# A state-space mixer between two expert layers: an instruction order of its own for even and odd turns on every engine

### What does this kernel compute?

```python
x = x + 0.5 * ffn(layernorm(x))        # 8192 tokens, 128 wide, 8 experts, top tokens of each expert
x = x + mixer_layer(layernorm(x))      # the change is here: 8 sequences of 1024 tokens
x = x + 0.5 * ffn(layernorm(x))

def mixer_layer(x):
    h = x + mixer(rmsnorm(x, norm1_w))
    hn = rmsnorm(h, norm2_w)
    return h + silu(hn @ gate_w.T) * (hn @ up_w.T) @ down_w.T

def mixer(x):                          # 4 heads of 64, 16 states
    z, xBC, dt_raw = split(x @ in_proj_w.T)
    u, Bm, Cm = split(silu(conv_b + causal_conv4(xBC)))
    Bm, Cm = Bm / (norm(Bm) + EPS), Cm / (norm(Cm) + EPS)
    dt, A = softplus(dt_raw + dt_bias), exp(A_log)
    # for each step t, head and state, from w = ys = 0:
    #   S  = 1 / (1 + dt^2 * A)
    #   w  = S * (w - dt * A * ys + dt * B * u)
    #   ys = ys + dt * w
    #   o  = sum over states of ys * C
    return (o + D * u) * silu(z) @ out_proj_w.T
```

### Which lines change?

Every engine gets one order for even turns and one for odd ones. The norm of h is taken by halves of the sequence. `act_a` is cut into quarters that stand between the gates; `act_bc` becomes a plain copy with the Silu of both sequences applied later; `xs` stands ahead of `hx` on GpSimd, and `hx` waits for the last gated product. `pe_inc` and `pe_y` are cut into halves with a wide product between. The first wave's filling stage on ScalarE is reordered in the same manner (not shown).

```diff
         def dve_dt(dve, ch, q):
...
             dve.tensor_scalar(theta[:], dt[:], sqA[:, 0:1], THETA_MIN, ALU.mult, ALU.max).then_inc(S["dt_ready"], 1)
+
+        def dve_under(dve, q):
             on(dve, "dt_ready", q + 1)
             dve.tensor_scalar(soft[:], theta[:], 1.0, None, ALU.min).then_inc(S["min_ready"], 1)
...
-        def dve_hs(dve, ch, b):
-            on(dve, "sd2_ready", b + 1)
-            ch.link(dve, dve.reciprocal(rh[:], sd2[:]))
-            for half in range(2):
-                for t in range(tiles_of[half].start, tiles_of[half].stop):
-                    last = dve.tensor_scalar(hs[:, t, :], h[:, t, :], rh[:, t:t + 1], None, ALU.mult)
-                last.then_inc(S["hs_ready"], 1)
+        def dve_hs(dve, ch, half, b):
+            its = tiles_of[half]
+            on(dve, "sd2_ready", 2 * b + half + 1)
+            ch.link(dve, dve.reciprocal(rh[:, its], sd2[:, its]))
+            for t in range(its.start, its.stop):
+                last = dve.tensor_scalar(hs[:, t, :], h[:, t, :], rh[:, t:t + 1], None, ALU.mult)
+            last.then_inc(S["hs_ready"], 1)
...
+        def dve_back_norm(dve, ch, back):
+            dve_yz(dve, 0, back)
+            dve_yz(dve, 1, back)
+            dve_h(dve, 0, back)
+            dve_squares(dve, 0, back)
+            dve_h(dve, 1, back)
+            dve_hs(dve, ch, 0, back)
+            dve_squares(dve, 1, back)
+            dve_hs(dve, ch, 1, back)
...
+        def dve_even(dve, ch, pre, conv, A, back):
...
+            dve_mask(dve, back)
+            dve_inc(dve, back)
...
+                dve_dt(dve, ch, A)
+            dve_state(dve, back)
...
+                dve_under(dve, A)
...
+                dve_conv(dve, 0, conv)
...
+                dve_over(dve, A)
+                dve_decay(dve, ch, A)
+            dve_back_norm(dve, ch, back)
...
+                dve_rstd(dve, ch, pre)
...
+                dve_phase(dve, ch, A)
...
+                dve_tap(dve, 1, 1, conv)
+            dve_gu(dve, 0, 0, back)
...
+            dve_gu(dve, 1, 0, back)
...
+                dve_moments(dve, ch, pre + 1)
+            dve_gu(dve, 1, 1, back)
...
+                dve_turns(dve, ch, A)
+            dve_gu(dve, 1, 2, back)
...
+                dve_norms(dve, ch, A)
+                dve_bcn(dve, ch, A)
+            dve_out(dve, back)
+
+        def dve_odd(dve, ch, pre, conv, B, back):
...
+                dve_cx(dve, B)
+            dve_inc(dve, back)
             dve_state(dve, back)
...
                 dve_wave_X(dve, ch, B)
...
                 dve_conv(dve, 0, conv)
...
+                dve_wave_Y(dve, ch, B)
+            dve_back_norm(dve, ch, back)
...
                 dve_rstd(dve, ch, pre)
...
                 dve_x(dve, B)
+            dve_gu(dve, 0, 0, back)
...
-            act.activation(bc_raw[:, at:at + 2 * ST, :], psF[:, 0:ST * HROWS].rearrange("p (g n) -> p g n", n=STATES), ACT.Silu) \
-               .then_inc(S["bc_ready"], 1)
+            act.copy(bc_raw[:, at:at + 2 * ST, :], psF[:, 0:ST * HROWS].rearrange("p (g n) -> p g n", n=STATES)) \
+               .then_inc(S["bc_read"], 1)
+
+        def act_silu_bc(act, q):
+            on(act, "bc_read", 2 * q + 2)
+            act.activation(bc_raw[:], bc_raw[:], ACT.Silu).then_inc(S["bc_ready"], 1)
...
+        def act_back_norm(act, A, pre, back):
...
+                act_sd(act, pre)
...
+                act_taps(act, 2 * A)
+            act_squares(act, 0, back)
+            act_h(act, 0, back)
+            act_squares(act, 1, back)
...
+                act_bc(act, 2 * A)
+            act_h(act, 1, back)
+            act.preload_act_table_set("silu_and_others")
+            act_hnT(act, 0, back)
+            act_hnT(act, 1, back)
...
             act_gate(act, 0, 1, back)
...
+                act_a(act, 0, pre)
             act_gate(act, 0, 2, back)
...
+        def pe_even(pe, pre, conv, A, back):
+
+            pe_tokens(pe, back)
...
+                pe_dt(pe, A)
+            pe_scores(pe, back)
+            pe_inc(pe, 0, back)
...
+                pe_u(pe, 0, conv, [("step_ready", 2 * conv * (TAPS - 1)), ("raw_ready", A + 1 if A is not None else 0)])
+            pe_inc(pe, 1, back)
+            pe_z(pe, 1, back)
+            pe_y(pe, 0, back)
+            pe_z(pe, 0, back)
+            pe_y(pe, 1, back)
+            pe_carried(pe, back)
...
+                pe_u(pe, 1, conv, [("step_ready", (2 * conv + 1) * (TAPS - 1)), ("bc_read", 2 * A + 1 if A is not None else 0)])
+            pe_end(pe, pre, A, back)
+
+        def pe_odd(pe, pre, conv, B, back):
...
+            pe_scores(pe, back)
+            pe_inc(pe, 0, back)
...
+                pe_rep(pe, 1, "crep_done", B)
+            pe_inc(pe, 1, back)
+            pe_z(pe, 1, back)
...
+                pe_u(pe, 0, conv, [("cx_ready", B + 1)])
+            pe_y(pe, 0, back)
+            pe_z(pe, 0, back)
+            pe_y(pe, 1, back)
+            pe_carried(pe, back)
...
         def pool_hx(pool, b):
             pool.wait_ge(x_loaded[b % 2], START + (b // 2) * 16 + 16)
-            on(pool, "hs_ready", 2 * b + 2)
+            on(pool, "gu_ready", 6 * b + 6)
```

More of the change, by code:

```diff
@@ L935, in dve_fill @@
             dve_dt(dve, ch, 0)
+            dve_under(dve, 0)
             dve_over(dve, 0)
@@ L995, in dve_turn @@
             dve_gu(dve, 1, 0, back)
+            if pre is not None and pre + 1 < BATCH:
+                dve_moments(dve, ch, pre + 1)
+            dve_gu(dve, 1, 1, back)
+            if A is not None:
+                dve_turns(dve, ch, A)
+            dve_gu(dve, 1, 2, back)
+            if A is not None:
+                dve_norms(dve, ch, A)
+                dve_bcn(dve, ch, A)
+            dve_out(dve, back)
+        def dve_odd(dve, ch, pre, conv, B, back):
+            dve_utok(dve, back)
+            if B is not None:
+                dve_bd(dve, B)
+            dve_mask(dve, back)
+            if B is not None:
+                dve_cx(dve, B)
+            dve_inc(dve, back)
+            dve_state(dve, back)
+            if B is not None:
+                dve_wave_X(dve, ch, B)
+            if conv is not None:
+                dve_conv(dve, 0, conv)
+            if B is not None:
+                dve_wave_Y(dve, ch, B)
+            dve_back_norm(dve, ch, back)
+            if pre is not None:
+                dve_rstd(dve, ch, pre)
+            if B is not None:
+                dve_x(dve, B)
+            dve_gu(dve, 0, 0, back)
+            if conv is not None:
+                dve_tap(dve, 1, 1, conv)
+            dve_gu(dve, 0, 1, back)
+            if conv is not None:
+                dve_tap(dve, 1, 2, conv)
+            dve_gu(dve, 0, 2, back)
+            if conv is not None:
+                dve_tap(dve, 1, 3, conv)
+            dve_gu(dve, 1, 0, back)
             dve_gu(dve, 1, 1, back)
             dve_gu(dve, 1, 2, back)
[L998 to L1004, removed]
             if pre is not None and pre + 1 < BATCH:
                 dve_moments(dve, ch, pre + 1)
+            dve_out(dve, back)
         def act_sd(act, b):
@@ L1124, in act_squares, with act_h @@
             act.activation(hs[:, tiles_of[half], :], h[:, tiles_of[half], :], ACT.Square).then_inc(S["sq_ready"], 1)
-        def act_h(act, b):
-            on(act, "ss_ready", 2 * b + 2)
-            act.activation(sd2[:], ss[:], ACT.Sqrt, bias=c["rms_eps"], scale=1.0 / P).then_inc(S["sd2_ready"], 1)
+        def act_h(act, half, b):
+            its = tiles_of[half]
+            on(act, "ss_ready", 2 * b + half + 1)
+            act.activation(sd2[:, its], ss[:, its], ACT.Sqrt, bias=c["rms_eps"], scale=1.0 / P).then_inc(S["sd2_ready"], 1)
         def act_hnT(act, half, b):
@@ L1143, in act_fill @@
             act_sd(act, 0)
-            act_a(act, 0)
+            for quarter in range(4):
+                act_a(act, quarter, 0)
             act_sd(act, 1)
+            for quarter in range(4):
+                act_a(act, quarter, 1)
+            act.preload_act_table_set("natural_log_exp_and_others")
             act_xnT(act, 0)
-            act_a(act, 1)
             act_xnT(act, 1)
-            act.preload_act_table_set("natural_log_exp_and_others")
             act_soft(act, ch, 0)
@@ L1159, in act_fill @@
             act_sd(act, 2)
-            act_a(act, 2)
             act.preload_act_table_set("natural_log_exp_and_others")
             act_decay(act, 0)
+            for quarter in range(4):
+                act_a(act, quarter, 2)
             act_xnT(act, 2)
@@ L1171, in act_fill, with act_even @@
             act_sd(act, 3)
-            act_a(act, 3)
+            for quarter in range(4):
+                act_a(act, quarter, 3)
             act_xnT(act, 3)
-        def act_turn(act, ch, pre, conv, A, B, back):
-            act.preload_act_table_set("natural_log_exp_and_others")
+        def act_back_norm(act, A, pre, back):
+            if pre is not None:
+                act_sd(act, pre)
+            if A is not None:
+                act_taps(act, 2 * A)
```

(143 more changed lines are left out.)

42 lines of the change are left out of this document (13 added, 29 removed).

### Where does the old version spend its time?

One profiled execution on the slowest core, in us unless ns is written; L12 is line 12 of the kernel. 1 busy time (PEld: TensorE's weight loads), 2 busy tenths in 40 slices (PEclk: granted clock), 3 DMA queues, 4 the chain that ended last, 5 costly groups with the idle time before them and its releaser, 6 DMA issues. The chain is left out here.

```text
span 1416.0 us, 24539 instructions
## 1 busy us (share of the span) xinstructions
PE 948.7 (67%) x10136; PEld 703.6 (50%) x10136; DVE 724.8 (51%) x1533; ACT 475.2 (34%) x623; POOL 436.3 (31%) x298
## 2 busy tenths in 40 slices
PE   4712778887134387878887888778739215987973
PEld 4612556655112265645574656455529214665652
DVE  6577442221236467667676766554346676333310
ACT  2100122222164564547554754434312001222230
POOL 0000688887412101020012000200000004688885
PEclk9999998898655588898989999889765555898997
DMA  7430133343310111021111210220034601333332
GB/s 218 135 52 34 32 73 55 58 74 43 81 39 2 30 32 37 12 45 49 29 34 30 56 23 18 48 44 17 1 104 142 133 0 56 51 59 72 58 59 29
DMA packets 114553, 76.52 MB, mean 54 GB/s; under 512 B 26128, under 2 KB 109072, under 8 KB 114320
## 3 DMA queue, kind: packets, MB, share of 16 engines
q1 hardware_dynamic: 58864, 48.78, 13.0%
q0 software_dynamic: 22528, 17.32, 9.6%
q10 hardware_dynamic: 33056, 8.91, 3.2%
HBM read 44.97 MB, written 29.88 MB: 53 GB/s over the span
## 5 line engine op out<-in xcount | busy, mean ns | idle before, releaser
L508 POOL DMA_INDIRECT f_e_rows<-normed,f_e_idx x128 | 144.9, 1132 | 198.2 <-DVE f_e_idx L472 160.4
L550 ACT ACTIVATE f_e_hid<-f_e_psH,f_e_we 128x512 f32<-128x512 f32 x128 | 87.9, 687 | 229.8 <-PE f_e_psH L582 227.5
L480 DVE TENSOR_TENSOR f_e_res<-f_e_psO,f_e_we 128x512 f32<-128x512 f32 x32 | 22.1, 692 | 264.7 <-PE f_e_psO L592 264.7
L592 PE MATMUL f_e_psO<-f_e_we,f_e_hid 128*128 128x128 f32 x1024 | 139.0, 301 | 5.7 <-ACT f_e_hid L550 5.6
L582 PE MATMUL f_e_psH<-f_e_rowsT,f_e_we 128*128 128x512 f32 x256 | 140.1, 682 | 1.4 <-ACT f_e_rowsT L543 1.3
L592 PEld LDWEIGHTS f_e_psO<-f_e_we,f_e_hid 128*128 128x128 f32 x1024 | 135.5, 217 | 10.7 <-ACT f_e_hid L550 10.7
L521 POOL DMA_INDIRECT out<-f_e_res,f_e_idx x64 | 104.5, 1633 | 28.1 <-issue 19.0
L521 POOL DMA_INDIRECT x<-f_e_res,f_e_idx x64 | 103.8, 1622 | 28.0 <-issue 18.3
L1486 POOL TENSOR_TENSOR m_xin<-m_xin,m_h 128x1024 f32<-128x1024 f32 x8 | 19.6, 2453 | 241.2 <-DVE m_hs L911 241.2
L582 PEld LDWEIGHTS f_e_psH<-f_e_rowsT,f_e_we 128*128 128x128 f32 x256 | 49.8, 214 | 68.4 <-ACT f_e_hid L550 42.4
L561 PE MATMUL f_e_psL<-f_e_ids,f_e_hot 128*128 128x16 bf16 x1024 | 66.7, 207 | 20.1 <-DVE f_e_hot L465 20.1
(11 more groups left out here) (226 smaller groups left out, 1913.6 us busy)
## 6 DMA issues: line engine op xcount, KB each, us to landing
f_e_we<-in_expert_w SPq DMA_DIRECT2D x16, 578.0 KB, 3.8
normed<-f_r_xn ACTq DMA_DIRECT2D x16, 512.0 KB, 3.8
f_r_xs<-in_x SPq DMA_DIRECT2D x8, 512.0 KB, 5.7
m_a<-x SPq DMA_DIRECT2D x8, 512.0 KB, 4.5
m_xin<-x SPq DMA_DIRECT2D x8, 512.0 KB, 4.1
m_Y<-m_YP SPq DMA_DIRECT2D x16, 256.0 KB, 3.7
m_X<-m_XP SPq DMA_DIRECT2D x64, 64.0 KB, 2.5
x<-m_xin SPq DMA_DIRECT2D x8, 512.0 KB, 3.2
```

The lines of the kernel that those rows point to most:

```text
L508: pool.indirect_dma_start(rows[k][:, n, :], None, normed[:, :], bass.IndirectOffsetOnAxis(idx[:, e, at:at + 1], 0)).then_inc(gathered[k], 16)
L550: act.activation(hid[k][:, f, :], psH[f % 2][:], ACT.Gelu_apprx_tanh, bias=we[e % 2][:, B1_AT + f:B1_AT + f + 1]).then_inc(hid_ready, 1)
L592: last = pe.matmul(psO[u % 2][:, n * P:(n + 1) * P], hid[u % 2][:, f, n * P:(n + 1) * P], we[e % 2][:, W2_AT + f * P:W2_AT + (f + 1) * P], ...
```

### How fast was the old version?

| | |
|---|---|
| median of three runs | 1417.19 us |
| the profiled execution, its own time | 1417.85 us |
| the profiled execution, span | 1416.0 us |
| mixer turn from 488 to 563 us (even): PE, DVE, ACT, POOL busy | 61.51, 48.85, 44.87, 6.63 us |
| mixer turn from 563 to 635 us (odd): PE, DVE, ACT, POOL busy | 57.46, 47.23, 36.16, 11.89 us |
| granted TensorE clock in these two turns | 0.86, 0.86 |

### Faster or slower?

New time over old: 0.9588, so faster.

The changed kernel takes 1358.86 us (median of four runs, 1357.27 to 1360.95) against 1417.24 us before (median of four): 58.4 us less, a ratio of 0.9588 with a 95% interval of 0.9569 to 0.9607. The profiled execution took 1357.42 us, with a span of 1355.2 us against 1416.0 us before.

What follows compares the result with a forecast made beforehand. TensorE was taken to set the pace in the mixer's turns, busy some 80% of the time. Savings of 13 + 7 + 7 + 1 + 12 less 8 us made 32 us less, 1385 us, between 1362 and 1404.

Steps and rivals of the forecast that it cites:

- Sum: 13 + 7 + 7 + 1 + 12 - 8 = 32 us: Mixer's turns: savings expected from TensorE's idle stretches, less about 8 us of new waiting; 32 us less, 1385 us.
- the gated products: TensorE's gu products wait 15.1 us in three odd turns for VectorE's wave work; moving that ahead should return 13 us.
- xs: TensorE waits 7.8 us for it in two turns; a in quarters and GpSimd making it before hx should return 7 us.
- the five places of the sum: TensorE's waits with expected savings in the mixer's turns: 13, 7, 7, 1 and 12 us.
- The issue waits: TensorE stops inside runs of small products, 20.5 and 14.1 us; wide products in the middle should return 12 of 34.6 us.
- The new waits: Even turns: carried products wait 1 to 2 us for VectorE's copies and scan; phase before gu, 1 to 2; about 8 total.
- the second wave: VectorE work ahead of the gu products in odd turns; moved before the norm, where VectorE idles over 5 us.
- The rival: Instructions arrive at a fixed rate, 34.6 us of stops stay, VectorE's new order loses 36 us: 1425 us; slower, chance 0.07.
- The four other waits: TensorE's waits in the turns apart from stops inside small-product runs; expected savings 13, 7, 7 and 1 us.
- the wait for bc_raw: TensorE waits 8.5 us, including a table load that a plain copy doesn't need; 7 us expected back.
- the norm by halves: Transposes start earlier, but ScalarE still loads its table after the second half's root; 1 of 7.7 us expected back.

### Why was the prediction wrong: the waits were found, the slow products behind them were not in the sum?

The main cause of the 58.4 us: in the mixer's turns TensorE stands idle for 39.3 us less (103.4 to 64.1 us), and its same 7105 products take 15.8 us less (447.81 to 432.06 us), since it runs less often at the lower clock behind a wait (mean granted clock in the turns 0.95 instead of 0.88). The prediction was 32 us less, 1385 us, with a range that ended at 1362 us; the time is 1358.86 us. It had the direction and most of the mechanism, and was too small.

**The step that failed: "Sum: 13 + 7 + 7 + 1 + 12 - 8 = 32 us".** It summed waits only, took a wait for what it is worth, and so put the time that the products themselves take at no change, without a reason; the page before had the granted clock of two turns, 0.86. Behind each of the ten longest waits of TensorE in the turns before (2.7 to 5.2 us) the next wide products ran at a granted clock of 0.50 to 0.58. The rows that would have shown it were in the same timeline: the gated products behind the wait of 4.98 us took 1.93 and 1.92 us, and 1.02 us elsewhere; the transposes of u behind the wait of 3.89 us for xs (the scaled input that GpSimd makes) 3.62 us, and 1.91 us elsewhere. Five useless products put into that wait, and five into each of the like waits of two other turns, made the kernel before 7 us faster (ratio 0.9949, 0.9927 to 0.9971), with the granted clock at 1.00 instead of 0.52 behind it. So the missing term, 15.8 us by the two profiles, is the clock. It is a balance: the output products, behind the wait for yz that grew, took 6.9 us more than before, so all others together took 22.7 us less. And it does not follow the sum of the waits: with the runs of small products whole again TensorE idled 75.5 us instead of 64.1 us in the turns and was busy for 429.84 us, no longer than in the changed kernel. Which waits the clock falls behind is not settled here: the longest ones above had it each time, shorter ones only at times (behind a wait of 1.93 us for yz the output products took 5.47 us, behind one of 1.38 us 3.84 us).

The waits by themselves came out near the forecast: 50.2 us won in the five places of the sum and 13.6 us lost in the places below, 36.6 us, and 39.3 us with the small rows; 32 us were forecast.

**The issue waits, mis-sized:** these are stops of TensorE inside its runs of small products, with nothing to wait for; 12 of 34.6 us were expected back from a wide product in the middle of each run. By all rows of the turns they went from 39.5 to 19.4 us, 20 us. With the runs of small products whole again they were 39.7 us, and the kernel 10 us slower: the wide products in the middle do it. The mechanism is late delivery of instructions; each of the 24 stops before and the 17 after ended 1.2 to 1.6 us behind the landing of a piece of 16,384 bytes. The rival, that instructions arrive at a fixed rate and the stops stay whatever the order, is half true: no two landings are closer than 3.1 us in the turns, but they pause when wide products stand together (8.4 us in one place with the runs whole), and the split uses that pause.

**The new waits, mis-sized:** 8 us expected, from the scan and from the phase ahead of the gated products. The carried products wait 1.7 us for the scan, the small ones 1.5 us for the copies, and the gated products 1.2 us. What grew most was not named, 10.4 us: the wait of the output products for yz (the scan's outputs times the gate z, made by VectorE) by 6.4 us, and 4.0 us for the sum that frees a PSUM bank (psB), which stands behind the normalising of B and C on VectorE. Of the 6.4 us, 4.0 us came in two even turns that had no such wait before (2.10 and 1.93 us); there VectorE itself waits 1.45 us for ScalarE's Silu of z. The other 2.4 us came in odd turns, most in one (3.55 instead of 1.38 us) where the second wave now stands ahead of yz. With the runs of small products whole the wait for yz was 6.9 us again, as before the change, and with the wave alone back behind the norm 10.8 us.

**The four other waits, right in size:** the gated products (the gate and up products of the gated layer) gave 13.9 us (13 expected), xs 7.8 us (7), the wait for bc_raw (the raw B and C, now a plain copy) 6.8 us (7), the norm by halves 1.6 us (1). Of the norm the reason given holds: ScalarE's table load of 1.28 us still follows the second half's root. Taking Silu straight from PSUM again brought 7.0 us of the wait for bc_raw back and cost 13 us; the rest is not the wait itself: TensorE's products took 7.8 us longer, 5.7 us of it the products of u right behind that wait.

**Right in size, and the reason only half right:** the 13.9 us of the gated products were put down to the second wave. With the wave put back behind the norm they waited 8.6 us, and the kernel was only 2 us slower. With GpSimd's sum of h put back to its early place, and the wave left in its new one, they waited 8.7 us. The other half is that sum: beside it a VectorE operation on 8 columns takes 2.33 us instead of 0.17 us, as it did in the kernel before (2.32 us), and that operation stands in front of the gated products. The prediction mentioned the move of that sum only for xs, so that 13 us fitted was in part luck.

**Not in the sum:** the filling stage, shorter by 3.3 us, and 2.3 us ahead of the mixer in unchanged code, taken here as a difference of two executions.

What stays open: undoing the four parts one at a time cost 10 us (small products whole), 2 us (the wave), 24 us (a in one piece and GpSimd's sum early; that sum alone 4 us, within the spread) and 13 us (Silu from PSUM), 49 us together. The remaining 9 us, the norm by halves and the joint effect were not tried by themselves.

### What carries over to other kernels?

Where one engine sets the pace, sum its idle time and its busy time separately: the same products at a different granted clock are part of what an order is worth, and the rows right behind a wait show it before anything is changed. A long run of very small products was limited here by the delivery of its instructions, and a wide product placed inside the run, not behind it, used the time in which they arrive. An order that shortens one wait can lengthen the next, and the products behind that one pay too: look at every wait that grows, not only at those that were aimed at. Before an operation of GpSimd is moved, look at which VectorE operations run beside it; a tiny one can take as long as the whole sum.

### What did the runs show of the hardware?

Two kinds of VectorE operations with two inputs in SBUF took longer beside GpSimd's: 0.17 us became 2.32 us beside a sum of 2.35 us, and two products of 2.36 us together became 6.65 us beside two of GpSimd. The page "SBUF — State Buffer" of the Trainium skill, section "Who interferes with whom", states that a VectorE instruction with two SBUF inputs contends with a GpSimd instruction that reads SBUF; the traces agree, with these numbers.

TensorE's instructions land in pieces of 16,384 bytes, in the turns before and after never less than 3.1 us apart and mostly 3.4 to 4.7 us where one piece followed the other; a stopped TensorE goes on 1.2 to 1.6 us behind a landing.

Not every product pays for the lower clock. The carried products of one turn (124 records of 128x64) took 7.83 us at a mean granted clock of 0.69 (first turn before) and 7.59 us at 1.00 (first turn after). The output products of one turn (32 records of 128x128) took 5.31 us at 0.68 and 3.68 us at 1.00 (third and fourth turn after).
